# Sixteen diagonal matrices on GpSimd: sixteen products with a scalar per partition in place of two products of two tensors

## The diff under test

For each of the two channel blocks, one product of two tensors over 128 x 1024 elements (the identity repeated eight times, and eight columns of `aT` spread over 128) becomes eight products of the 128 x 128 identity with one column of `aT` as a scalar per partition. The values, their place and the signal after the last product of a block are the same; GpSimd has 14 more instructions.

```diff
             def diagonals(c):
 
-                pool.tensor_tensor(diag[:, c], spread(ident, 1, NS - 2 * NCH), spread(aT[:, c, NCH:NS - NCH], 2, P), ALU.mult) \
-                    .then_inc(sig["diag_ready"], 1)
+                for n in range(NS - 2 * NCH):
+                    last = pool.tensor_scalar(diag[:, c, n, :], ident, aT[:, c, NCH + n:NCH + n + 1], 1.0, ALU.mult, ALU.mult)
+                last.then_inc(sig["diag_ready"], 1)
```

## The program it belongs to

```python
x = x + cross_attention(layernorm(x), ctx, ctx)   # 16 heads of 64
x = x + selective_scan_layer(layernorm(x))        # 16 states, rank 64
x = x + sign_mlp(layernorm(x))                    # 256(+-) -> 1024 -> 1024 -> 256

def selective_scan(u, delta, A, B, C, D):         # A = -exp(A_log), 256 channels x 16 states
    dA = einsum('bld,dn->bldn', delta, A)
    dB_u = einsum('bld,bld,bln->bldn', delta, u, B)
    dA_shift = concatenate([dA[:, 1:], zeros_like(dA[:, :1])], axis=1)
    dA_cumsum = exp(flip(cumsum(flip(dA_shift, 1), 1), 1))
    xs = cumsum(dB_u * dA_cumsum, axis=1) / (dA_cumsum + 1e-12)
    return einsum('bldn,bln->bld', xs, C) + u * D
```

## The kernel as it stood

| | before |
|---|---|
| time, median of 3 runs (lowest to highest) | 103.48 us (102.81 to 110.49) |
| the profiled execution's own time | 102.67 us |
| its span, slowest core (range over cores) | 100.2 us (96.3 to 100.2) |
| PE busy | 88.3 us, 88% |
| DVE busy | 63.9 us, 64% |
| ACT busy | 57.4 us, 57% |
| POOL busy | 35.5 us, 35%, 39 instructions |

### One profiled run, no edit

One profiled execution on the slowest core, in us unless ns is written; L12 is line 12 of the kernel. 1 busy time (PEld: TensorE's weight loads), 2 busy tenths in 40 slices (PEclk: granted clock), 3 DMA queues, 4 the chain that ended last, 5 costly groups with the idle time before them and its releaser, 6 DMA issues.

```text
span 100.2 us, 1763 instructions; the slowest of 8 cores (96.3 to 100.2 us)
## 1 busy us (share of the span) xinstructions
PE 88.3 (88%) x637; PEld 75.3 (75%) x637; DVE 63.9 (64%) x151; ACT 57.4 (57%) x137; POOL 35.5 (35%) x39
## 2 busy tenths in 40 slices
PE   5938698975999998899999999889998979999990
PEld 1218598964999997899988884664667867989980
DVE  1350238279647979998868834569699941586551
ACT  5200062294556898689999922339999902655530
POOL 3000765970404099990000070069931630000000
PEclk9995799999589999999999999999999999999999
DMA  2499998999999999920000000000000000000001
GB/s 56 58 348 290 300 289 262 340 372 315 268 335 300 71 32 57 353 85 0 7 0 0 0 0 0 0 0 0 7 0 0 0 0 0 0 0 7 0 0 52
DMA packets 4167, 10.53 MB, mean 105 GB/s; under 512 B 576, under 2 KB 1472, under 8 KB 3648
## 3 DMA queue, kind: packets, MB, share of 16 engines
q1 hardware_dynamic: 4160, 10.43, 39.0%
HBM read 10.30 MB, written 0.13 MB: 104 GB/s over the span
## 4 chain that ended last, share of the span: by engine, by line
PE 65%; DVE 18%; DMA 6%; issue 3%; ACT 2%; POOLq 1%; POOL 1%; SPq 0%; DVEq 0%
PE ps L409 23%; PE ps L699 7%; DMA wq<-in_wq 6%; PE ps L401 5%; PE ps L402 4%; PE ps L608 4%; PE ps L536 4%; PE ps L494 3%; PE ps L451 3%; DVE terms L1110 3%; DVE probs L1000 3%; DVE qk_lo L984 2%; DVE driven L1103 2%; PE ps L726 2%; PE ps L478 2%
## 5 line engine op out<-in xcount | busy, mean ns | idle before, releaser
L751 ACT CAST qk_hi<-ps 128x512 fp32r<-128x512 f32 x8 | 4.2, 600 | 12.7 <-PE ps L451 12.7
L1017 DVE SCALAR_TENSOR_TENSOR zT<-last_probs,rows,ps 128x256 f32<-128x256 f32 x16 | 7.0, 476 | 4.8 <-PE ps L409 4.7
L760 ACT ACTIVATE probs<-ps,neg_max 128x257 f32<-128x257 f32 x16 | 7.7, 488 | 4.0 <-DVE neg_max L991 3.9
L699 PE MATMUL ps<-h,w 128*128 128x256 f32 x64 | 8.2, 284 | 0.1
L699 PEld LDWEIGHTS ps<-h,w 128*128 128x128 f32 x64 | 7.7, 188 | 0.5 <-DVE h L1150 0.3
L626 PE MATMUL ps<-driven,tri_b 128*128 128x256 f32 x32 | 7.5, 381 | 0.5 <-DVE driven L1103 0.5
L409 PE MATMUL ps<-ctxT_hi,qk_hi 128*128 128x258 f32 x32 | 7.4, 314 | 0.4 <-DVE qk_lo L984 0.3
L626 PEld LDWEIGHTS ps<-driven,tri_b 128*128 128x128 f32 x32 | 5.9, 190 | 2.0 <-issue 1.3
L317 POOL TENSOR_TENSOR ctx_lo<-ctx_raw,ctx_hi 128x512 fp32r<-128x512 f32 x4 | 5.2, 1295 | 6.0 <-ACT ctx_hi L787 5.8
L1000 DVE TENSOR_SCALAR probs<-probs,inv_sum 128x257 f32<-128x257 f32 x16 | 6.9, 477 | 0.3
L409 PE MATMUL ps<-pT_hi,ctx_hi 128*128 128x256 f32 x32 | 7.1, 306 | 0.0
(11 more groups left out here) (166 smaller groups left out, 236.6 us busy)
## 6 DMA issues: line engine op xcount, KB each, us to landing
ctxT_raw<-in_ctxT SPq DMA_DIRECT2D x4, 258.0 KB, 9.9
wq<-in_wq SPq DMA_DIRECT2D x2, 512.0 KB, 7.9
wkT<-in_wk SPq DMA_DIRECT2D x2, 512.0 KB, 8.9
ctx_raw<-in_ctx SPq DMA_DIRECT2D x4, 256.0 KB, 11.0
wv<-in_wv SPq DMA_DIRECT2D x1, 1024.0 KB, 13.6
wo<-in_wo SPq DMA_DIRECT2D x1, 1024.0 KB, 16.7
k<-in_k SPq DMA_DIRECT2D x1, 1024.0 KB, 17.4
a_rows<-in_a_rows SPq DMA_DIRECT2D x1, 1024.0 KB, 8.5
```

The costliest lines, as they stand in the source:

```text
L699: return pe.matmul(bank(H2_BANK[i], 2 * P, j * 2 * P), w1[:, c, f:f + P], parts(h1, c), start=first, stop=(c == FC - 1), skip_group_check= ...
L760: last = act.activation(probs[u % PB][:, gi, 0:SK], bank(2 * (u % 2) + gi, SK), ACT.Exp, bias=neg_max[:, u % PB, gi:gi + 1], accum_out=row ...
L1017: last = dve.scalar_tensor_tensor(zT[:, c, half * H // 2:(half + 1) * H // 2, b * L:(b + 1) * L], last_probs[u % 2][:].rearrange("p (h q) ...
```

## Timing with the edit

New time over old: 0.969, so faster.

The changed kernel took 101.3 us (median; 99.76 to 109.86) beside 103.28 us (102.81 to 110.49) of the kernel before: a ratio of 0.969, 95% interval 0.961 to 0.978. Ratios compare runs in the faster of two states alone, and of the changed kernel's four runs two were in it. Timed again on one chip it took 101.98 us beside 102.93 us (23 runs of the kernel before), a ratio of 0.985 (0.977 to 0.992). The forecast was 102.7 us.

What follows compares the result with a forecast made beforehand. TensorE was taken to set the pace at 3.52 us per unit. Up to 0.96 us of hold, less some tenths for a second unit, gave 0.7 us net: 103.4 us base to 102.7 us, range 101.8 to 103.9.

Steps and rivals of the forecast that it cites:

- net gain: Whole kernel: 0.7 us saved by releasing VectorE's held normalisations, all of it passed on because TensorE is the limit behind it.
- GpSimd's own time: Diagonal products on GpSimd: about 6.0 us in place of 3.80, later work 2.2 us later, none reaching the end.
- What holds VectorE: Fifth unit's normalisations: VectorE held out until a running two-input GpSimd product ends; short products hold at most 0.75 us per unit.
- The rival: Back-to-back short GpSimd products hold VectorE from 38.0 until 42.4; time 105.5 us; chance of slower by over 2%: 0.06.
- The size of the hold: VectorE's pair held 1.68 us, costing TensorE up to 0.96 us: 0.69 idle, 0.27 in the next unit.
- What is given back: Attention units beside later GpSimd work: GpSimd busy 2.2 us longer, so a second unit can lose some tenths.

## Afterwards

### Why the forecast had the mechanism right and the size wrong

**The main cause.** VectorE's normalisation of the fifth of the attention's eight units no longer waits for a long GpSimd instruction. Its two products took 2.30 us beside the two 1.9 us products on GpSimd (the hold), and 0.75 us beside the sixteen of 0.36 us. TensorE needs these probabilities; from the start of GpSimd's last context subtraction to the final output product the slowest core took 62.65 us before and 61.57 us after. With the old products moved behind the last normalisation it took 61.56 us, the same gain without a change to the products.

**The step that failed.** The forecast had the direction and the engine that waits right. What failed is its net gain: 0.7 us, where 1.4 us was measured. It sized the hold at 0.96 us of TensorE's time (1.11 measured), took off 0.26 us for a second unit (nothing on the slowest core), and put the time outside the span at nothing without a reason (0.32 us).

**GpSimd's own time: right.** The forecast said that the sixteen products cost GpSimd about 6.0 us in place of 3.80 and that nothing of it reaches the end. They took 5.75 us, and GpSimd still sat idle for 9.24 us before its next task with a reader.

**What holds VectorE: half right.** The forecast put the hold down to a running GpSimd product with two tensor inputs and counted on short products to let VectorE in. Two products with one tensor input, 2.0 us each, held the pair just as long (2.50 us; ratio 1.003), and sixteen short ones with two tensor inputs did not (0.76 us). The rival, that short products back to back keep VectorE out until all sixteen have ended, would have shown as a pair of several us; it took 0.75. The number of inputs does not matter for these products; the length of one instruction does. The Trainium skill, "SBUF — State Buffer", section "SBUF: two separate sides", says that the ports which VectorE and GpSimd share are an exclusive lock, kept by whoever starts first for its whole instruction. The trace agrees for these float32 products: the pair ended 0.15 us after the second 2.0 us product.

**The size of the hold: too small.** The forecast added TensorE's idle time of 0.69 us and 0.27 us in the next unit to 0.96 us. From start to start the first of these units took 4.38 us. In the kernel before, TensorE turned the unit ahead of the held one at 36.01 and the held one at 40.39:

```profile
36.01 0.60 PE L494 MATMUL ps<-ident,probs 128*128 128x128 f32 x4
```

A regular unit takes 3.53, so this is 0.85 and not 0.69: the idle time is counted from the modelled end of the last product, and the matrix products in the timeline overlap. With 0.26 us in the unit behind it (3.79 beside 3.53) this gives 1.11 us, near the 1.08 measured.

**What is given back: expected, and not there on the slowest core.** The forecast took off about 0.26 us for a second held unit, as GpSimd is busy longer. Three pairs took 0.73 to 0.91 us there, and TensorE kept its 3.53 us. Where the units reach GpSimd's later work (three rows of weights, then a sum with a bias) at another moment it did happen: on three of the eight cores of the profile after the change, the seventh unit's pair took 1.86 to 1.94 us. The timelines of one of them:

```profile
38.83 3.54 POOL L334 TENSOR_SCALAR w<-k,sign 128x1024 fp32r<-128x1024 uint8 x3
42.35 0.76 POOL L369 TENSOR_TENSOR xb<-rows,bo 128x256 f32<-128x256 f32 x1
...
41.41 1.86 DVE L1001 TENSOR_SCALAR probs<-probs,inv_sum 128x257 f32<-128x257 f32 x2
...
46.38 0.66 PE L495 MATMUL ps<-ident,probs 128*128 128x128 f32 x4 [0.23 <-DVE probs L1001]
```

These three cores kept little of the gain, but none of them was the slowest (96.4 to 97.9 us beside 100.3), so the time did not see it. The range of the gain over cores comes from this and from what sets the fifth unit at all: on cores that come early, ScalarE waits for the second-layer weights to land (up to 1.13 us in the kernel before) and the unit is late without any hold.

**What the forecast left out.** The time less the slowest core's span fell from 2.46 to 2.14 us. Fourteen one-column memsets on GpSimd, added to the kernel before, lowered it in the same way, from 2.50 to 2.12 us, with the hold still there. So some 0.3 us go with the 14 added instructions and not with the hold; why, no run here shows.

**The sum.** 1.08 us in the span and 0.32 us outside make 1.4 us, 1.4% of 102.9 us; the repeated timing gave 1.5% (0.8 to 2.3). The first timing gave 3.1% on two runs, 99.76 and 100.14 us, in which no core's mean clock was below 0.98. In 39 of 40 later runs of the kernel before, the slowest core's mean clock was below 0.97, and its cores at 0.98 had a median span of 98.5 us beside 100.1 at 0.965 and 101.3 at 0.95. The forecast's range made no room for which cores lose clock in a few runs, and its base of 103.4 us, a median of three runs, lay 0.5 us above the 102.9 us of 23 later ones. The gain of 1.4 in place of 0.7 us, that base and the clocks of two runs together are why 101.3 us lies under its 101.8. The base was luck, and so were the clocks as far as is known.

**What stays open.** Among runs with no core's mean clock below 0.9, 7 of 25 of the three kernels without the hold (the changed one, the one with the products moved, the one with sixteen short products of two tensors) had no core below 0.97, and 2 of 63 of the three with it. The losses early in the attention lie ahead of the products (in the kernel before, the slowest core's clock was at half, 1.2 GHz, from 8.0 to 11.4 and from 25.0 to 28.5 us, and the products start at 36.4), so the change cannot act on them; whether the missing hold also spares some cores the loss in the scan, or this is chance, no run here separates.

### What to carry to other kernels

Work on an engine with ample slack can still hold another: look in the other engine's timeline for one instruction that takes several times its usual duration, and see what ran beside it. The remedy is then to make each instruction of the slack engine short, even at a higher total (5.75 us in place of 3.80), or to move it to where nothing that it holds is running; both gave the same 1.1 us here. And a kernel timed by its slowest core needs a comparison of cores at equal clock, or many runs, before a gain of 1 or 3% can be told apart.

### What the runs showed of the hardware that was not expected

A 128x128 product on GpSimd took 0.36 us with a scalar and 0.38 us with two tensors, yet 2048 columns with a scalar took about as long (2.0 us) as 1024 with two tensors (1.9). So the second tensor cost next to nothing at 128 columns and, by an estimate from half of these 2.0 us, nearly double at a thousand.

The hold is not special to the diagonal products. A row of second-layer weights, from bytes to fp32r, holds VectorE as well, and so does the sum with the bias. On the core of the changed kernel shown above, GpSimd's third row and its sum, and the seventh unit's two normalisations one by one:

```profile
41.19 1.19 POOL L334 TENSOR_SCALAR w<-k,sign 128x1024 fp32r<-128x1024 uint8 x1
42.35 0.76 POOL L369 TENSOR_TENSOR xb<-rows,bo 128x256 f32<-128x256 f32 x1
...
41.41 1.12 DVE L1001 TENSOR_SCALAR probs<-probs,inv_sum 128x257 f32<-128x257 f32 x1
42.45 0.82 DVE L1001 TENSOR_SCALAR probs<-probs,inv_sum 128x257 f32<-128x257 f32 x1
```

One normalisation takes 0.36 us elsewhere; here the first ended about 0.15 us after the row, and the second as long after the sum. In the kernel before, on a core whose clock never fell, a pair ran at its usual speed among the same rows. There the first normalisation started 0.15 us before the end of the second row, the second 0.13 us after the start of the third, and it was the third row that took longer, 1.40 us in place of 1.19:

```profile
37.82 1.19 POOL L333 TENSOR_SCALAR w<-k,sign 128x1024 fp32r<-128x1024 uint8 x1
39.00 1.40 POOL L333 TENSOR_SCALAR w<-k,sign 128x1024 fp32r<-128x1024 uint8 x1
...
38.86 0.36 DVE L1000 TENSOR_SCALAR probs<-probs,inv_sum 128x257 f32<-128x257 f32 x1
39.13 0.36 DVE L1000 TENSOR_SCALAR probs<-probs,inv_sum 128x257 f32<-128x257 f32 x1
```

So either engine can hold the other. In the seven profiles a normalisation started 214 times beside a GpSimd instruction that still had over 0.2 us to run. 171 of them ended about 0.15 us after that instruction; the other 43 started within 0.14 us of the start of such a row and ran at once, and the row took 1.33 to 1.40 us. Shorter rows might give back what the three cores above lost; no run tried it.

VectorE's operations with an operand in PSUM were not held beside the long products: in the kernel before, the low parts of the probabilities took 0.76 us at 37.09, inside the first product, and 0.75 to 0.76 elsewhere.

```profile
37.09 0.76 DVE L1007 TENSOR_TENSOR pT_lo<-ps,pT_hi 128x256 fp32r<-128x256 f32 x2
```
